# A decoder layer on eight cores: the widening of the inverse sums on ScalarE, and new orders for every engine

**Profile.** One profiled execution on the slowest core, in us unless ns is written; L12 is line 12 of the kernel. 1 busy time (PEld: TensorE's weight loads), 2 busy tenths in 40 slices (PEclk: granted clock), 3 DMA queues, 4 the chain that ended last, 5 costly groups with the idle time before them and its releaser, 6 DMA issues.

```text
span 76.7 us, 1492 instructions; the slowest of 8 cores (75.2 to 76.7 us)
## 1 busy us (share of the span) xinstructions
PE 67.7 (88%) x490; PEld 54.0 (70%) x490; DVE 51.4 (67%) x126; ACT 47.7 (62%) x114; POOL 42.5 (55%) x67
## 2 busy tenths in 40 slices
PE   6987999999999989978986997999999999999600
PEld 2337878778767565646553887999989999999500
DVE  0002349579999999999799606977793287782860
ACT  6101895747897898977954999824986554472000
POOL 5000003796994994945199999954999002600230
PEclk9999999999999999999999999999999999999999
DMA  0879899998100000000000000000000000210012
GB/s 10 172 209 127 212 407 316 332 279 322 42 0 3 7 3 4 4 9 0 4 0 0 0 0 0 0 0 9 0 0 0 0 0 9 68 68 0 0 40 97
DMA packets 2923, 5.28 MB, mean 69 GB/s; under 512 B 996, under 2 KB 1764, under 8 KB 2660
## 3 DMA queue, kind: packets, MB, share of 16 engines
q1 hardware_dynamic: 2916, 5.19, 23.8%
HBM read 4.64 MB, written 0.52 MB: 67 GB/s over the span
## 4 chain that ended last, share of the span: by engine, by line
PE 55%; DVE 21%; DMA 6%; issue 6%; ACT 6%; POOLq 1%; POOL 1%; SPq 0%
PE psum L1074 16%; PE psum L1065 13%; DMA xT<-x_t 6%; PE psum L910 5%; DVE row_sum L657 5%; DVE probs L645 5%; PE psum L886 4%; PE psum L1029 4%; DVE row_max L652 3%; PE psum L973 3%; PE psum L959 3%; PE psum L932 3%; DVE xn L696 2%; ACT L499 2%; PE psum L920 1%
## 5 line engine op out<-in xcount | busy, mean ns | idle before, releaser
L499 ACT ACTIVATE psum<-psum,consts_c 128x256 f32<-128x256 f32 x18 | 8.0, 453 | 8.0 <-PE psum L1065 8.0
L317 POOL TENSOR_TENSOR probs<-probs,row_max 128x616 f32<-128x616 f32 x8 | 9.7, 1216 | 4.6 <-DVE row_max L652 4.5
L724 DVE TENSOR_TENSOR hid_l<-psum,hid_h 128x256 fp32r<-128x256 f32 x18 | 7.2, 414 | 7.0 <-ACT hid_h L505 7.0
L1065 PE MATMUL psum<-xn_h,w_h 128*128 128x256 f32 x36 | 10.7, 298 | 0.6 <-DVE hid_l L724 0.6
L1074 PE MATMUL psum<-w_h,hid_h 128*128 128x256 f32 x36 | 10.4, 288 | 0.1
L1074 PE MATMUL psum<-w_h,hid_l 128*128 128x256 f32 x36 | 10.2, 282 | 0.0
L1074 PE MATMUL psum<-w_l,hid_h 128*128 128x256 f32 x36 | 10.1, 281 | 0.0
L1065 PE MATMUL psum<-xn_l,w_h 128*128 128x256 f32 x36 | 10.1, 281 | 0.0
L1065 PE MATMUL psum<-xn_h,w_l 128*128 128x256 f32 x36 | 10.1, 280 | 0.0
L330 POOL TENSOR_TENSOR rstd<-mean_var,neg_half 128x1 f32<-128x1 f32 x4 | 2.3, 564 | 11.6 <-DVE mean_var L740 11.6
L301 POOL TENSOR_TENSOR rstd<-mean_var,neg_half 128x1 f32<-128x1 f32 x4 | 2.2, 552 | 10.7 <-DVE mean_var L635 10.6
(11 more groups left out here) (93 smaller groups left out, 174.6 us busy)
## 6 DMA issues: line engine op xcount, KB each, us to landing
w_f<-w SPq DMA_DIRECT2D x2, 1152.0 KB, 12.3
wT<-w_att SPq DMA_DIRECT2D x4, 256.0 KB, 7.2
out<-resid SPq DMA_DIRECT2D x4, 128.0 KB, 1.7
rows_b<-rows SPq DMA_DIRECT2D x1, 384.0 KB, 7.2
xT<-x_t SPq DMA_DIRECT2D x2, 128.0 KB, 3.7
xT<-x_t SPq DMA_DIRECT2D x1, 256.0 KB, 5.1
ctxT<-ctx_t SPq DMA_DIRECT2D x1, 256.0 KB, 5.4
v_turn_rest<-v_f SPq DMA_DIRECT2D x4, 6.5 KB
```

Of the source, the lines that this page charges most:

```text
L317: g.tensor_tensor(part, part, row_max[:, u].unsqueeze(2).to_broadcast([P, GH, KEYS]), ALU.subtract).then_inc(shifted, 1)
L499: s_.activation(up_out(n), up_out(n), ACT.Gelu, bias=consts_c[:, c:c + 1]).then_inc(gelu_done, 1)
L724: v.tensor_tensor(hid_l[:, n % RING], up_out(n), hid_h[:, n % RING].bitcast(F32), ALU.subtract).then_inc(hid_low, 1)
L1065: e = t_.matmul(up_out(n), w[:, d, cols], xp[:, b, kind, d], start=(d == 0 and w is w1_h and xp is xn_h), stop=(d == DT - 1 and w is w1_l))
```

**Starting point.**

| | before |
|---|---|
| time, median of 3 runs | 78.52 us (78.51 to 83.5) |
| profiled execution, its own time | 78.46 us |
| its span, slowest core (all cores) | 76.7 us (75.2 to 76.7) |
| PE busy | 67.7 us, 88% |
| PE weight loads busy | 54.0 us, 70% |
| DVE busy | 51.4 us, 67% |
| ACT busy | 47.7 us, 62% |
| POOL busy | 42.5 us, 55% |
| granted TensorE clock, slowest core | 0.998 |

**Reference program.**

```
x   (16, 256, 256)   ctx (16, 77, 256)   mask (16, 256, 77), True = masked out

def attn(x):      # self-attention, softmax over axis 1
    scores = einsum('bid,bjd->bij', x, x)
    return einsum('bij,bjd->bid', softmax(scores, axis=1), x)

def xattn(x, ctx, mask):     # 16 heads of 16 columns, 77 keys
    Q, K, V = heads(x @ w_q.T), heads(ctx @ w_k.T), heads(ctx @ w_v.T)
    scores = where(mask, -1e9, Q K^T / 4)
    return merge(softmax(scores) @ V) @ w_o.T + b_o

def feed_forward(x, gamma, w1, b1, w2, b2):
    return gelu(rms_norm(x, gamma) @ w1 + b1) @ w2 + b2

x = layernorm(x + attn(x))
x = layernorm(x + xattn(x, ctx, mask))
# the router selects every token (256 of 256), so both branches act on all tokens:
x = layernorm(x + feed_forward(x, light..., 256 -> 128 -> 256)
                + feed_forward(x, heavy..., 256 -> 1024 -> 256))
```

**Change tried.**

`widen` moves from VectorE to ScalarE, as an `ACT.Copy` with the same operands. The lists of calls of all engines are put in a new order. Below, the diff is cut: the tail of the ScalarE, VectorE and TensorE lists and most of GpSimd's are left out. It has no instruction that loads an activation table; such loads are placed when the kernel is compiled.

```diff
@@ -351,54 +351,54 @@
             a_power(1)
             x1_offset(1)
             set_limit()
+            a_power(2)
             spread_k(0)
+            x1_offset(2)
             add_bo(0)
-            a_power(2)
             a_power(3)
-            x1_offset(2)
             x1_offset(3)
+            spread_v(0)
             shift(0)
+            shift(1)
             spread_k(1)
-            shift(1)
             shift(2)
+            low_w1(0, 0)
+            shift(3)
+            low_w2(0)
+            shift(4)
+            shift(5)
             add_bo(1)
-            shift(3)
-            low_w1(0, 0)
-            shift(4)
-            spread_v(0)
-            shift(5)
+            shift(6)
             spread_v(1)
-            shift(6)
-            add_bo(2)
+            low_w1(1, 0)
             shift(7)
-            n_power(0)
-            low_w2(0)
-            n_power(1)
-            join_b2()
-            low_w1(1, 0)
             low_w1(0, 1)
             low_w1(1, 1)
+            n_power(0)
+            n_power(1)
+            low_w2(1)
...
@@ -466,6 +466,11 @@
                     act.wait_ge(pv_done, u % GROUPS + 1)
                 s_.activation(pT[:, u % P_RING].rearrange("p c i -> p (c i)"), t_out, ACT.Copy).then_inc(p_copied, 1)
 
+            def widen(k):
+                act.wait_ge(rows_inverted, k + 1)
+                s_.activation(inv_wide[:, k].rearrange("p j h c -> p (j h) c"),
+                              turn_inv_sum[:, k].unsqueeze(2).to_broadcast([P, TOK * GH, DK]), ACT.Copy).then_inc(widened, 1)
+
             def copy_inverse(k):
                 act.wait_ge(inv_turned, k + 1)
                 act.wait_ge(pv_done, k + 1)
@@ -507,100 +512,104 @@
 
             a_exponentials(0)
             copy_x(0)
+            a_exponentials(1)
             a_scale(0)
-            a_exponentials(1)
             a_scale(1)
             copy_x(1)
             a_exponentials(2)
             a_exponentials(3)
             a_scale(2)
             a_scale(3)
+            copy_k()
             normed_x1(0)
-            copy_k()
             copy_x1t(0)
             normed_x1(1)
             copy_q(0)
             copy_x1t(1)
+            copy_v(0)
+            normed_x1(2)
             copy_q(1)
+            normed_x1(3)
             copy_q(2)
-            normed_x1(2)
-            normed_x1(3)
-            copy_v(0)
+            high_w1(0, 0)
+            copy_x1t(2)
+            high_w1(1, 0)
             exponentials(0)
+            copy_v(1)
             copy_q(3)
-            copy_x1t(2)
             exponentials(1)
-            copy_v(1)
             copy_q(4)
+            high_w2(0)
+            copy_p(0)
             exponentials(2)
-            copy_p(0)
-            high_w1(0, 0)
             copy_q(5)
             copy_p(1)
             exponentials(3)
             copy_p(2)
-            high_w1(1, 0)
+            high_w1(0, 1)
             exponentials(4)
+            widen(0)
             copy_p(3)
+            high_w1(1, 1)
             copy_inverse(0)
             exponentials(5)
+            widen(1)
+            high_w1(0, 2)
             copy_p(4)
-            high_w1(0, 1)
             copy_inverse(1)
             exponentials(6)
             copy_p(5)
-            high_w2(0)
+            exponentials(7)
             copy_p(6)
-            high_w1(1, 1)
-            exponentials(7)
+            widen(2)
             copy_inverse(2)
+            widen(3)
             copy_p(7)
             high_heavy(0, 0)
             high_heavy(0, 1)
-            high_w1(0, 2)
+            high_w2(1)
             high_light(0, 0)
             high_w1(1, 2)
             copy_inverse(3)
+            high_light(0, 1)
             gelu(0)
             high_hidden(0)
+            high_w2(2)
             gelu(1)
-            high_light(0, 1)
-            high_w2(1)
             gelu(2)
...
@@ -663,11 +672,6 @@
                 v.reciprocal(turn_inv_sum[:, k].rearrange("p (j h) -> p j h", h=GH),
                              row_sum[:, TOK * GROUPS * b + gr:TOK * GROUPS * (b + 1):GROUPS]).then_inc(rows_inverted, 1)
 
-            def widen(k):
-                dve.wait_ge(rows_inverted, k + 1)
-                v.tensor_copy(inv_wide[:, k].rearrange("p j h c -> p (j h) c"),
-                              turn_inv_sum[:, k].unsqueeze(2).to_broadcast([P, TOK * GH, DK])).then_inc(widened, 1)
-
             def normalise(k):
                 b, gr = divmod(k, GROUPS)
                 dve.wait_ge(pv_done, k + 1)
@@ -750,19 +754,19 @@
             a_row_max(1)
             a_inverse(1)
             a_row_max(2)
+            a_inverse(2)
             a_row_max(3)
-            a_inverse(2)
             a_residual(0)
             a_statistics(0)
+            a_inverse(3)
             a_moment(0)
-            a_inverse(3)
             a_residual(1)
             a_statistics(1)
...
@@ -770,96 +774,92 @@
             mask_scores(1)
             row_maxima(1)
             mask_scores(2)
+            sum_rows(0)
             row_maxima(2)
-            sum_rows(0)
             mask_scores(3)
             sum_rows(1)
             row_maxima(3)
             mask_scores(4)
+            row_maxima(4)
+            mask_scores(5)
             sum_rows(2)
-            row_maxima(4)
+            row_maxima(5)
             inverse_rows(0)
-            mask_scores(5)
-            widen(0)
+            mask_scores(6)
             sum_rows(3)
-            row_maxima(5)
-            mask_scores(6)
-            inverse_rows(1)
             row_maxima(6)
             normalise(0)
+            inverse_rows(1)
+            mask_scores(7)
             sum_rows(4)
-            widen(1)
-            mask_scores(7)
+            row_maxima(7)
+            normalise(1)
             sum_rows(5)
-            normalise(1)
-            row_maxima(7)
             sum_rows(6)
             b_residual(0)
             inverse_rows(2)
             b_statistics(0)
-            widen(2)
+            sum_rows(7)
             n_moment(0)
             b_residual(1)
             n_floor(0)
             b_statistics(1)
             n_moment(1)
+            b_moment(0)
             n_floor(1)
+            b_moment(1)
             rms_norm(0)
-            sum_rows(7)
+            inverse_rows(3)
             rms_norm(1)
             normalise(2)
-            inverse_rows(3)
-            widen(3)
             low_heavy(0, 0)
             low_heavy(0, 1)
-            b_moment(0)
             low_light(0, 0)
+            low_light(0, 1)
             low_hidden(0)
             normalise(3)
-            low_light(0, 1)
-            b_moment(1)
             low_hidden(1)
...
@@ -1114,6 +1114,7 @@
             a_context(1)
             project_k()
             a_context(2)
+            project_v(0)
             turn_x1(0)
             a_context(3)
             query(0)
@@ -1122,24 +1123,23 @@
             query(1)
             query(2)
             score(1)
-            project_v(0)
+            turn_x1(2)
+            turn_x1(3)
+            query(3)
             score(2)
-            turn_x1(2)
-            query(3)
-            turn_x1(3)
             project_v(1)
+            query(4)
             score(3)
-            query(4)
             turn_probs(0)
+            query(5)
             score(4)
-            query(5)
             turn_probs(1)
             score(5)
             turn_probs(2)
             score(6)
-            turn_inverse(0)
             turn_probs(3)
             attend(0)
+            turn_inverse(0)
             score(7)
             turn_probs(4)
             attend(1)
@@ -1148,28 +1148,28 @@
             project_out(0)
             turn_probs(6)
             project_out(1)
+            turn_inverse(2)
             attend(2)
-            turn_inverse(2)
             turn_probs(7)
             turn_xn(0)
             turn_xn(1)
+            turn_inverse(3)
             attend(3)
-            turn_inverse(3)
             up(0)
             up(1)
             up(2)
             up(3)
+            down(0)
             up(4)
-            down(0)
             project_out(2)
             up(5)
+            project_out(3)
             down(1)
-            project_out(3)
             up(6)
             down(2)
+            turn_xn(2)
             up(7)
             down(3)
-            turn_xn(2)
             turn_xn(3)
             down(4)
             up(8)
...
```

More of the change, by code:

```diff
@@ L353, in _ @@
             set_limit()
+            a_power(2)
             spread_k(0)
+            x1_offset(2)
             add_bo(0)
-            a_power(2)
             a_power(3)
-            x1_offset(2)
             x1_offset(3)
+            spread_v(0)
             shift(0)
+            shift(1)
             spread_k(1)
-            shift(1)
             shift(2)
-            add_bo(1)
-            shift(3)
-            low_w1(0, 0)
-            shift(4)
-            spread_v(0)
-            shift(5)
+            low_w1(0, 0)
[3 more added lines that the diff above has]
```

(98 more changed lines are left out.)

**Outcome.** New time over old: 0.9945, so faster.

The changed kernel takes 78.0 us (median of 4 runs, 77.94 to 78.07) against 78.53 us before (median of 4): the ratio is 0.9945, with a 95% interval of 0.9926 to 0.9965. It is faster by 0.4 us by this ratio (0.5 us by the medians), where 0.2 us slower was forecast. One of the four executions before was a slow one (83.5 us), which the ratio leaves out. The time lies in the forecast range, on the other side of the kernel before.

A forecast was written before the change was run, and what follows sets the result against it. VectorE was taken to set the pace up to the first GELU, TensorE afterwards. Terms -1.5 +0.86 +0.3 +0.8 gave +0.4 us, partly recovered, so 78.7 us, range 77.5 to 79.9.

The forecast's parts named there:

- VectorE relieved, up to the second normalised tile: Ahead of the second normalised tile: three copies (1.67 us) leave, two moments and one reciprocal come, idle 0.5 us closes; -1.5 us.
- value projection ahead of the first scores: First value projection, now ahead of the first turn of x1, lands straight on the path to the first scores: +0.86 us.
- ScalarE as a second limit: Before the first hidden stage: ScalarE takes four copies of about 0.4 us with about 1 us to spare; +0.3 us charged.
- ScalarE from the tiles to the first GELU: Turned tiles to first GELU: ScalarE gains a w2 part and the second light tile, loses a w1 part; +0.8 us.
- partly recovered: The summed +0.4 us is partly won back where TensorE's other waits shrink; no size given.
- VectorE sets the pace: VectorE limits from first head scores to first GELU; afterwards TensorE runs almost without a gap.
- The table load stays ahead of the first GELU: With no explicit load in the diff, the 1.28 us load stays on the path that held TensorE until 46.49 us.
- The way to a slower end: A ScalarE copy waiting for a reciprocal delays the next exponential, some 0.2 us per unit; with late first GELU, 80.3 us.

**Why the prediction was wrong in its direction.**

**The main cause of the measured outcome.** The kernel became 0.4 us faster because VectorE, which is busy for 97% of the stretch from the first masked scores to the second normalised tile, lost three widening copies there, with lists in which it could use the time: the stretch went from 23.86 to 22.60 us. Nearly all of the 1.26 us was given up again at two other places, 0.54 us ahead of the first scores and 0.69 us between the normalised tiles and the first GELU, and 0.28 us was gained behind the first GELU. These three came with the new orders, as the run that keeps the orders and puts the widening back has them too. Both parts of the change are needed. With the new orders and the widening left on VectorE the kernel took 79.53 us, 1.1 us more than before; with the widening on ScalarE and the old orders 82.58 us, and with one transpose of TensorE moved besides 78.71 us; together they take 78.0 us.

The forecast was a sum of four terms, +0.46 us (written as +0.4), of which about half was expected back, to give 78.7 us. Measured, on the slowest cores and with the start taken from the first context matmul:

| term | forecast, us | measured, us |
|---|---|---|
| VectorE relieved, up to the second normalised tile | -1.5 | -1.26 |
| value projection ahead of the first scores | +0.86 | +0.54 |
| ScalarE as a second limit | +0.3 | none seen |
| ScalarE from the tiles to the first GELU | +0.8 | +0.69 |
| from the first GELU to the last `down` | "partly recovered", no figure | -0.28 |
| sum | +0.46 before the last row | -0.31 |

- **VectorE sets the pace: right, with the size nearly right.** With the widening back on VectorE and all new orders kept, the stretch was 23.98 us again: three copies, priced at 1.67 us, were worth 1.38 us of it, and the new orders alone lengthened it by 0.12 us, where the moments, the reciprocal and the filled idle time had been priced at +0.1 us. The idle time was filled: the eighth row sum now runs where VectorE had waited 0.54 us for the second projection. But the second normalised tile then waited 0.28 us for GpSimd's reciprocal root, which the sum left out. That it was all a matter of busy time was wrong, though: with the widening on ScalarE in the old orders and one transpose moved, VectorE was busy for 1.0 us less and the stretch was shorter by only 0.1 us, with a new wait of 0.6 us for a copy of inverses.
- **The value projection costs its 0.86 us in full: the first mis-sized term, and a step that failed.** The first scores came 0.54 us later, not 0.86. The third and fourth reciprocals of the self-attention had moved up in VectorE's list, and the third context matmul started 0.24 us earlier, counted from the first; the sum has no term for it. And the projection was not the only limit. Put back behind the second scores, it let the first ones start just 0.1 us earlier on most cores, since GpSimd had the spread keys only then, and the whole kernel took 79.45 us, 1.4 us more, since VectorE then waited 1.7 us for scores. With the new orders that early projection was worth its price.
- **ScalarE becomes a second limit: the second mis-sized term, and the other step that failed.** The prediction gave ScalarE "about 1 us to spare in the 21 us" before the hidden stage. That was misread: in the stretch of 23.86 us it was busy for 19.05, so it had 4.8 us to spare. In the trace after it was busy for 19.77 us of 22.60 and waited 1.8 us in one piece shortly before the end of it. The four copies took 409 ns each, all ahead of the turned tiles, and VectorE never waited for ScalarE. These are its waits in that stretch of the kernel after:

```profile
DVE xn L700 <- POOL rstd L322: 0.3, 1, 0.3
DVE probs L654 <- PE psum L973: 0.2, 1, 0.2
```

- **What turned the sign.** The two mis-sized terms were 0.32 and 0.3 us too dear. Without one of them the forecast would have been 78.4 us, hardly a change, and without both about 0.4 us faster, as measured. That this comes out so well is partly luck: the relief of VectorE was 0.24 us smaller than forecast, and the longer list of ScalarE 0.11 us cheaper.
- **ScalarE's longer list ahead of the first GELU, +0.8 us: right.** The stretch grew from 4.14 to 4.83 us. The w2 part alone was not worth its 0.84 us, however: with it moved into ScalarE's 1.8 us wait, the first GELU came 0.44 us earlier, as the light tile then waited for VectorE's low heavy tile, and the kernel took 77.79 us.
- **The table load stays ahead of the first GELU: right.** It starts at 43.62 us, where it stood at 43.73 us before. That it lies on the path was tested: with one dummy GELU in ScalarE's 1.8 us wait the load went there, and the kernel took 76.64 us, 1.4 us less, about three times what the whole change gained. The Trainium skill, "ScalarE: Activation LUTs", section "Step-by-step: what each stage is for", says that the compiler places the load right before the activation that needs it; this trace agrees, 0.01 us ahead of the GELU. Its section "Table sets: the hidden batching unit" says that cheap functions such as copy are in every set; the run agrees, as the copies from 38.44 us on ran behind the load, which ended at 37.94 us, and the GELU at 43.15 us needed no second one.
- **The gain of 0.28 us behind the first GELU** was named and not sized. It belongs to the new orders: with them and the widening on VectorE, first GELU to last matmul took 26.91 to 26.95 us, as in the kernel after, against 27.19 to 27.23 us before. TensorE resumed 0.09 us sooner after the GELU; which calls gave the rest, no run shows.
- **The way to a slower end**, ScalarE in strict order holding up the next exponential, did not come about in the changed kernel. The run with the widening on ScalarE in the old orders showed how near it is: there it was TensorE that stood in its list for 1.8 us, for one copy of 0.4 us, and the kernel took 82.58 us.

One core of the eight, in the profile after, needed 62.55 us from the first context matmul to the end of its last matmul, and the others 61.64 to 61.70. There ScalarE waited for w1, whose first high copy now stands ahead of the first exponential; the row is of core 4:

```profile
18.75 0.52 ACT L494 ACTIVATE w_h<-w_f 128x384 fp32r<-128x384 f32 x1 [0.92 <-DMA w_f<-w]
```

So a late arrival can cost a single core 0.9 us, and the time is that of the slowest. In this profile it was not: the core had started early, and its span was 75.8 us, that of the slowest 76.3. Before, all eight cores needed the same 62.0 us.

**What to carry to other kernels.**

Moving an operation off the engine that sets the pace gains only what that engine's list can use: look, for each moved operation, at which list its consumer stands in and what stands behind it there, before adding up busy times. A new call ahead of the path's start is priced as the difference to the next limit and not at its own length, so find what else arrives just then (here the spread keys, which left 0.1 us to gain by taking the projection away again). Before an engine is called a second limit, read its busy time in the stretch: here 4.8 us were free. And where a table load stands ahead of the activation that the busiest engine waits for, a one-column dummy activation in an earlier wait was worth more (1.4 us) than the whole change (0.4 us).

**What the hardware showed.**

- In the run with the widening on ScalarE in the old orders, TensorE stood for 1.8 us at one transpose on every core. On seven of the eight its granted clock fell, during the wait or soon after it, to its lower level (0.50, that is 1.2 of 2.4 GHz), on the slowest core from about 28.6 to 35.4 us, and full clock came back after. Turned probabilities of four matmuls took 1.06 us there and 0.63 us otherwise; the other runs had full clock throughout that stretch. The eighth core kept the full clock through the same wait and lost 1.7 us up to its last matmul; the seven lost 3.2 to 4.4 us. By this comparison of cores well under half of the slowest core's loss came with the standing and the waits behind it, and the rest went with the lower clock; no run holds the clock alone.
- The table load ahead of the first GELU took 1.28 us in every profile and no further idle time stood beside it: in the kernel after, the activation before it ended at 43.60 us, it ran from 43.62 to 44.90, and the GELU started at 44.91. The Trainium skill, "ScalarE: Activation LUTs", section "What ACT_TABLE_LOAD costs", gives 1283 ns and a drain of about 1380 ns more, 2.66 us in all; here the measurement decides, and only the 1283 ns show. Taken out from between two activations, it gave back 1.45 us, as neighbours overlap by some 0.1 us when no load stands between them (the light tile ended at 43.28 us there, and the GELU started at 43.15).
- A wait in the profile can be shorter than what it costs. TensorE's row after has 1.13 us of waiting for the first low hidden tile, but matmuls that otherwise start every 0.12 us started at 44.88 and 46.29 us, a loss of 1.29 us, because the modelled end of a matmul lies behind the start of the next one. With the table loaded earlier TensorE went on 1.34 us sooner, which fits the loss and not the wait.

```profile
44.76 0.28 PE L1065 MATMUL psum<-xn_l,w_h 128*128 128x256 f32 x1
44.88 0.28 PE L1065 MATMUL psum<-xn_h,w_l 128*128 128x256 f32 x1
```
